# A graph layer on eight cores: 24 steps of the last block ride with the second group, and GpSimd makes the output rows

## What was changed

The first 24 steps of the last block are streamed as a fourth block beside the second group's three, in six chunks of 1,024 KB, and multiplied and summed with them; the sums for that block are folded by themselves and added into the last block's accumulator by two matmuls. xw is made for the other 40 steps only. The second group's last chunk of two steps isn't added on VectorE: TensorE multiplies it from the ring by the column of ones. The degree matmuls now stand behind the first chunk of the last block and the neighbour products behind its second (before: behind the sixth and the second). The output rows of the first seven blocks come from GpSimd; a separate variance-plus-epsilon step takes the place of the step that made a shift; the last block's relu sum moves from ScalarE to VectorE.

```diff
-GROUPS = (4, 3, 1)
-STEPS = ((4,) * 16, (4,) * 16, (2, 2) + (4,) * 14 + (2, 2))
+SETS = (4, 3, 1)
+JOINT_STEPS = 24
+JOINT_BLOCKS = SETS[1] + SETS[LAST]
+GROUPS = (SETS[0], JOINT_BLOCKS, SETS[1], SETS[LAST])
+SET = (0, 1, 1, LAST)
+FROM = (0, 0, JOINT_STEPS, JOINT_STEPS)
+STEPS = ((4,) * 16, (4,) * 6, (4,) * 9 + (2, 2), (4,) * 9 + (2, 2))
+PART = 8
+X_PARTS = (NB - JOINT_STEPS) // PART
-DEGREES_AT = (None, 2, 5)
+DEGREES_AT = (None, 2, 0)
+SUMMED = GROUP_END[LAST - 1] - 1
...
 # GpSimd
+            for g in range(LAST):
+                pool.wait_ge(tail_step, step(g, "INV_STD"))
+                for k in own(g):
+                    last = pool.tensor_scalar(out_sb[:, k, :], y[:, k, :], moments[:, k, 0:1], inv_std[:, k:k + 1],
+                                              ALU.subtract, ALU.mult)
+                last.then_inc(out_made, 1)
 # ScalarE
-                act.wait_ge(tail_step, step(g, "MOMENTS"))
-                for k in own(g):
-                    last = nc.scalar.activation(std[:, k:k + 1], moments[:, k, 1:2], ACT.Sqrt, bias=eps_m[:, k:k + 1])
+                act.wait_ge(tail_step, step(g, "VAR"))
+                nc.scalar.activation(std[:, cols(g)], var_y[:, cols(g)], ACT.Sqrt).then_inc(std_made, 1)
-                act.wait_ge(tail_step, step(g, "SHIFT"))
-                for k in own(g):
-                    last = nc.scalar.activation(out_sb[:, k, :], y[:, k, :], ACT.Identity, bias=shift[:, k:k + 1],
-                                                scale=inv_std[:, k:k + 1])
-            nc.scalar.activation(relu[:, k, :], z[:, k, :], ACT.Relu, accum_out=relu_sum[:, :]).then_inc(relu_made, 1)
 # VectorE
+                    if c.steps < SUM_STEPS:
+                        dve.wait_ge(sums_folded, c.set * FOLDS + 1)
+                    to = part[:, 0:c.steps, 0:blocks, :]
+                    nc.vector.tensor_tensor(to, to, src, ALU.add).then_inc(chunk_summed, 1)
...
+                nc.vector.scalar_tensor_tensor(out=relu[:, k, :], in0=z[:, k, :], scalar=0.0, in1=ones_row[:, :],
+                                               op0=ALU.max, op1=ALU.mult,
+                                               accum_out=relu_sum[:, :]).then_inc(tail_step, 1)
...
             for c in CHUNKS[0:SUMMED]:
+                if c.steps < SUM_STEPS == CHUNKS[c.index - 1].steps:
+                    fold_sums(c.set, 0, c.index)
                 add_chunk(c)
+                if c.index + 1 == JOINT_END:
+                    fold_joint()
 # TensorE
+                if g == 1:
+                    pe.wait_ge(joint_copied, 1)
+                    nc.tensor.matmul(last_ps[:, 0:D], hT[g][:, SETS[g] * P:JOINT_BLOCKS * P], w_neigh, start=False,
+                                     stop=False, skip_group_check=True)
...
                 pe.wait_ge(sums_folded, (g + 1) * FOLDS)
...
+                    c = CHUNKS[SUMMED]
+                    for s in range(c.steps):
+                        for k in range(SETS[g]):
+                            at = s * c.cols + k * P
+                            last = nc.tensor.matmul(deg_ps[:, k:k + 1], ring[:, c.slot, at:at + P], ones[:, :],
+                                                    start=False, stop=True, skip_group_check=True)
                 last.then_inc(deg_made, 1)
+                if g == 1:
+                    pe.wait_ge(joint_folded, FOLDS)
+                    nc.tensor.matmul(last_ps[:, D:D + 1], sums[g][:, 0, SETS[g], :], ones[:, :], start=False,
+                                     stop=False, skip_group_check=True)
```

More of the change, by code:

```diff
@@ L16 @@
 LN_EPS = 1e-5
-GROUPS = (4, 3, 1)
-STEPS = ((4,) * 16, (4,) * 16, (2, 2) + (4,) * 14 + (2, 2))
[L21 to L24, removed]
+SETS = (4, 3, 1)
+LAST = len(SETS) - 1
+START = [sum(SETS[:g]) for g in range(len(SETS))]
+JOINT_STEPS = 24
+JOINT_BLOCKS = SETS[1] + SETS[LAST]
+GROUPS = (SETS[0], JOINT_BLOCKS, SETS[1], SETS[LAST])
+BASE = (START[0], START[1], START[1], START[LAST])
+SET = (0, 1, 1, LAST)
[3 more added lines that the diff above has]
+X_PARTS = (NB - JOINT_STEPS) // PART
 SLOTS = 14
@@ L32 @@
 TRANSPOSE_OWN_AT, SELF_PART_AT = 2, 3
-TURN_AT = (4, 5, 7, 9, 11, 12, 14, 16)
-PRODUCT_AT = (5, 6, 8, 10, 12, 13, 15, 17)
-START_LAST_AT = 23
+TURN_AT = (4, 6, 8, 10, 12)
+PRODUCT_AT = (5, 7, 9, 11, 13)
 NEIGHBOURS_AT = (None, 2, 1)
-DEGREES_AT = (None, 2, 5)
+DEGREES_AT = (None, 2, 0)
 ENDING_AT = 4
 CENTRE_AT = 3
-assert sum(GROUPS) == OWN and all(sum(s) == NB for s in STEPS) and max(GROUPS) * P <= BANK
-assert GROUPS[LAST] == 1 and PART * D <= BANK and OWN <= PART
+assert sum(SETS) == OWN and all(f + sum(s) in (JOINT_STEPS, NB) for f, s in zip(FROM, STEPS))
+assert SETS[LAST] == 1 and max(GROUPS) * P <= BANK and PART * D <= BANK and OWN <= PART
 F32 = mybir.dt.float32
@@ L53, in __init__ @@
         self.index, self.group, self.number, self.first, self.steps = index, group, number, first, steps
+        self.set = SET[group]
         self.cols = GROUPS[group] * P
@@ L63, in plan_chunks @@
     for g, steps in enumerate(STEPS):
-        for number, s in enumerate(steps):
-            chunks.append(Chunk(len(chunks), g, number, sum(steps[:number]), s, at))
+        for i, s in enumerate(steps):
+            number = sum(c.set == SET[g] for c in chunks)
+            chunks.append(Chunk(len(chunks), g, number, FROM[g] + sum(steps[:i]), s, at))
             at += chunks[-1].width
@@ L71 @@
 SLOT_WIDTH = max(c.width for c in CHUNKS)
[L72 to L79, removed]
+GROUP_END = [1 + max(c.index for c in CHUNKS if c.set == g) for g in range(len(SETS))]
+JOINT_END = 1 + max(c.index for c in CHUNKS if c.group == 1)
+SUMMED = GROUP_END[LAST - 1] - 1
+assert len(CHUNKS) <= SUMMED + SLOTS and CHUNKS[SUMMED].steps == 2
+HIDDEN_STEPS = ("DEG", "Z", "NORM_SQ", "RELU", "EPS_DEG", "M", "Y", "STATS", "EPS_M", "MOMENTS", "VAR", "INV_STD")
+LAST_STEPS = ("DEG", "Z", "EPS_DEG", "EPS_DEG_SQ", "NORM_SQ", "RELU", "CROSS", "OWN_VAR", "MEAN_SHARE", "SQUARES", "M", "REST",
               "MEAN", "Y", "Y_CENTRED", "INV_STD", "OUT")
-OWN_X_STEPS = ("STATS", "MOMENTS", "CENTRED", "SCALED", "VAR_EPS")
+OWN_X_STEPS = ("ONES", "STATS", "MOMENTS", "CENTRED", "SCALED", "VAR_EPS")
 def own_x(name):
@@ L110, in gnn_resnorm @@
         w_neigh_pair = sb("w_neigh_pair", [P, 2 * D])
-        sums = [sb(f"sums{g}", [P, SUM_STEPS * n * P]) for g, n in enumerate(GROUPS[:LAST])]
+        sums = [sb(f"sums{g}", [P, SUM_STEPS, n, P]) for g, n in enumerate((SETS[0], JOINT_BLOCKS))]
         x_pairs = sb("x_pairs", [P, PART // 2, P])
-        xw = sb("xw", [P, NB, D + 1])
+        xw = sb("xw", [P, NB - JOINT_STEPS, D + 1])
         xT = sb("xT", [D + 1, OWN, P])
-        hT = [sb(f"hT{g}", [P, n * P]) for g, n in enumerate(GROUPS[:LAST])]
+        hT = [sb(f"hT{g}", [P, n * P]) for g, n in enumerate((SETS[0], JOINT_BLOCKS))]
         z_self = sb("z_self", [P, OWN, D])
@@ L129, in gnn_resnorm @@
         moments = sb("moments", [P, OWN, nc.vector.BN_AGGR_DIM])
+        var_y = sb("var_y", [P, OWN])
         std = sb("std", [P, OWN])
         inv_std = sb("inv_std", [P, OWN])
-        shift = sb("shift", [P, OWN])
         out_sb = sb("out_sb", [P, OWN, D])
@@ L148, in gnn_resnorm @@
         y_centred = sb("y_centred", [P, D])
+        ones_row = sb("ones_row", [P, D])
         hT_ps = [ps(f"hT_ps{g}", [P, BANK]) for g in range(LAST)]
@@ L179, in gnn_resnorm @@
         sums_folded = sem("sums_folded")
+        joint_folded = sem("joint_folded")
+        joint_copied = sem("joint_copied")
         deg_made = sem("deg_made")
@@ L193, in own @@
         def own(g):
-            return range(BASE[g], BASE[g] + GROUPS[g])
+            return range(START[g], START[g] + SETS[g])
         def cols(g):
-            return slice(BASE[g], BASE[g] + GROUPS[g])
+            return slice(START[g], START[g] + SETS[g])
         def zn(g, k):
@@ L202, in zn @@
                 return last_ps[:, 0:D]
-            return zn_ps[g][:, (k - BASE[g]) * D:(k - BASE[g] + 1) * D]
+            return zn_ps[g][:, (k - START[g]) * D:(k - START[g] + 1) * D]
         block = ctx.enter_context(nc.Block())
@@ L221, in _ @@
             sp.wait_ge(out_made, LAST)
-            sp.dma_start(out[:, 0:BASE[LAST], :], out_sb[:, 0:BASE[LAST], :]).then_inc(out_stored, 16)
+            sp.dma_start(out[:, 0:START[LAST], :], out_sb[:, 0:START[LAST], :]).then_inc(out_stored, 16)
             sp.wait_ge(tail_step, step(LAST, "OUT"))
@@ L270, in copy_hT @@
                 act.wait_ge(chunk_multiplied, GROUP_END[g])
-                nc.scalar.activation(hT[g][:, :], hT_ps[g][:, 0:GROUPS[g] * P], ACT.Copy).then_inc(hT_copied, 1)
+                nc.scalar.activation(hT[g][:, 0:SETS[g] * P], hT_ps[g][:, 0:SETS[g] * P],
+                                     ACT.Copy).then_inc(hT_copied, 1)
+                if g == 1:
+                    joint = slice(SETS[g] * P, JOINT_BLOCKS * P)
+                    nc.scalar.activation(hT[g][:, joint], hT_ps[g][:, joint], ACT.Copy).then_inc(joint_copied, 1)
             def make_norm(g):
```

(117 more changed lines are left out.)

6 lines of the change are left out of this document (removed).

## The computation

```python
# x: (8192, 64), adj: (8192, 8192) of zeros and ones, W: (128, 64), b: (64,), all float32
deg = jnp.clip(jnp.sum(adj, axis=1, keepdims=True) + 1.0, 1.0, None)
h_neigh = (adj @ X + X) / deg
z = jnp.concatenate([X, h_neigh], axis=1) @ W + b
out = jax.nn.relu(z)
norm = jnp.linalg.norm(out, axis=1, keepdims=True)
return layernorm(x + out / jnp.maximum(norm, L2_EPS))   # eps 1e-5
```

## Where the time went without the edit

| what | value |
|---|---|
| time, median of 3 (range) | 124.5 us (124.11 to 124.91) |
| profiled execution: its time, its span on core 0 | 124.08 us, 122.4 us |
| spans of the 8 cores | 118.0 to 122.4 us |
| granted clock, core 0 and core 1 | 0.975 and 1.000 |
| PE, DVE, ACT, POOL busy (core 0) | 71%, 62%, 16%, 1% |
| HBM read, whole span | 35.72 MB, 294 GB/s read and written |

### Its profile

The page is one execution under the profiler, slowest core; times in us unless marked ns, Lnnn a source line. Parts: engine busy times, 40 slices in busy tenths (PEclk is TensorE's granted clock), DMA queues, the critical chain, the costliest instruction groups (busy, mean ns, idle before and its releaser), DMA issues.

```text
span 122.4 us, 1926 instructions; the slowest of 8 cores (118.0 to 122.4 us)
## 1 busy us (share of the span) xinstructions
PE 86.6 (71%) x676; PEld 46.5 (38%) x676; DVE 75.6 (62%) x116; ACT 19.2 (16%) x44; POOL 1.0 (1%) x9
## 2 busy tenths in 40 slices
PE   0000069999999998989969999958545777972930
PEld 0000023447364353436424467423112315962930
DVE  2000044769596667866859786999976788274053
ACT  0000500031132111113211230000022201003211
POOL 3000000000000000000000000000000000000000
PEclk9999999999999999999999999999999999999595
DMA  3988999999999999999999999999999999994200
GB/s 86 249 248 263 332 329 329 329 351 332 340 332 340 361 332 329 332 345 340 346 326 347 355 339 340 338 313 357 339 321 303 331 287 360 339 294 165 83 0 11
DMA packets 7785, 36.10 MB, mean 295 GB/s; under 512 B 992, under 2 KB 1760, under 8 KB 5600
## 3 DMA queue, kind: packets, MB, share of 16 engines
q1 hardware_dynamic: 7632, 35.92, 88.3%
q10 hardware_dynamic: 144, 0.07, 0.6%
HBM read 35.72 MB, written 0.26 MB: 294 GB/s over the span
## 4 chain that ended last, share of the span: by engine, by line
SPq 57%; DMA 23%; PE 10%; issue 5%; DVE 2%; ACT 0%; DVEq 0%; ACTq 0%
SPq L218 56%; DMA ring<-adj 23%; PE last_ps L508 8%; PE hT_ps L497 1%; PE zn_ps L576 1%; PE deg_ps L588 1%; ACT hT L271 0%; SPq L211 0%; SPq L216 0%; SPq L215 0%; DVE z L431 0%; DVE out_sb L471 0%; DVE square L437 0%; DVE y L463 0%; DVE y_centred L466 0%
## 5 line engine op out<-in xcount | busy, mean ns | idle before, releaser
L497 PE MATMUL hT_ps<-ring,x_sb 128*64 128x512 f32 (+1 forms) x256 | 56.4, 566 | 27.6 <-DMA ring<-adj 27.6
L320 DVE TENSOR_TENSOR sums<-sums,ring 128x2048 f32<-128x2048 f32 (+1 forms) x28 | 56.7, 2025 | 17.4 <-DMA ring<-adj 17.3
L497 PEld LDWEIGHTS hT_ps<-ring,x_sb 128*64 128x64 f32 x256 | 17.9, 139 | 53.3 <-issue 50.4
L316 DVE TENSOR_TENSOR sums<-ring 128x1024 f32<-128x1024 f32 (+1 forms) x4 | 4.3, 1088 | 16.1 <-DMA ring<-adj 16.1
L508 PE MATMUL last_ps<-xw,ring 128*64 128x65 f32 x256 | 10.0, 245 | 3.0 <-issue 3.0
L508 PEld LDWEIGHTS last_ps<-xw,ring 128*64 128x64 f32 x256 | 9.6, 160 | 3.5 <-issue 3.3
L541 PEld LDWEIGHTS z_self_ps<-w_neigh_pair,x_pairs 128*128 128x128 f32 x64 | 7.8, 191 | 4.7 <-issue 4.7
L541 PE MATMUL z_self_ps<-w_neigh_pair,x_pairs 128*128 128x128 f32 x64 | 9.1, 285 | 0.0
L265 ACT ACTIVATE xw<-z_self_ps 128x512 f32<-128x512 f32 x8 | 4.8, 600 | 21.1 <-PE z_self_ps L541 21.1
L262 ACT ACTIVATE x_pairs<-last_ps 128x512 f32<-128x512 f32 x8 | 4.8, 596 | 11.3 <-PE last_ps L526 11.3
L526 PEld LDWEIGHTS last_ps<-identity,x_sb 128*128 128x128 f32 x32 | 3.4, 141 | 6.3 <-issue 6.3
(11 more groups left out here) (63 smaller groups left out, 31.7 us busy)
## 6 DMA issues: line engine op xcount, KB each, us to landing
ring<-adj SPq DMA_DIRECT2D x16, 1024.0 KB, 32.7
ring<-adj SPq DMA_DIRECT2D x16, 768.0 KB, 28.7
ring<-adj SPq DMA_DIRECT2D x14, 256.0 KB, 11.8
x_sb<-x SPq DMA_DIRECT2D x1, 2048.0 KB, 11.2
ring<-adj SPq DMA_DIRECT2D x4, 128.0 KB, 15.3
out<-out_sb SPq DMA_DIRECT2D x1, 224.0 KB, 2.7
params_sb<-params ACTq DMA_DIRECT2D x1, 64.0 KB, 11.4
out<-out_sb SPq DMA_DIRECT2D x1, 32.0 KB, 1.5
```

What stands on the lines that cost most here:

```text
L316: nc.vector.tensor_tensor(to, src[:, 0:half], src[:, half:c.width], ALU.add).then_inc(chunk_summed, 1)
L320: nc.vector.tensor_tensor(part[:, :], part[:, :], src, ALU.add).then_inc(chunk_summed, 1)
L497: last = nc.tensor.matmul(hT_ps[g][half * D:(half + 1) * D, 0:c.cols], x_sb[:, j, :], ring[:, c.slot, s * c.cols:(s + 1) * c.cols], start= ...
```

## On the chip

Run time went up by 3.4%.

The kernel with the change takes 128.58 us (median of 6, 127.97 to 129.87) against 124.66 us (median of 6, 124.11 to 126.94) for the kernel before on the same chip. It is slower: the ratio is 1.031 by the two medians, and 1.0336, 95% interval 1.027 to 1.0401, by means without the kernel before's one slower execution (126.94 us). The profiled execution took 128.04 us; its cores span 123.2 to 126.5 us (before 118.0 to 122.4), and their mean granted clocks are 0.948 to 0.983 (before 0.975 to 1.000).

What follows compares the result with a forecast made beforehand. The prediction took the DMA queues to bound the stream and the slowest core's TensorE wait and lowered clock to make its excess; 124.5 - 0.4 = 124.1 us, no change, range 122.3 to 126.2.

Steps and rivals of the forecast that it cites:

- The stream is bound by the DMA and doesn't change: Adjacency stream: DMA queues bind, share 1.02 at 335 GB/s in 104 to 108 us; same bytes, no stream time removed.
- The second group's end moves back, and its folds end near 108.0 us: Second group's end: 24 x 64 KB later, about 4.6 us; core 0's last large chunk at 103.7, folds near 108.0 us.
- Degrees about 2.4 us, neighbour products ready near 112.2, TensorE done at 116.4, VectorE's ending at 116.9: After core 0's folds: 18 degree records, one chunk, neighbour products, then 128 records at 32 ns and VectorE's 4.6 us ending.
- The long idle time is filled and the clock holds: Slowest core, last stretch: TensorE's 3.03 us wait is filled, its clock no longer falls to 0.50; gain some 0.6 us.
- Typical cores lose 1 to 2 us but stay below the slowest: Cores other than the slowest, whole kernel: 1 to 2 us later, yet still ending before the slowest core.
- The strongest way to slower: Folds wait ahead of last chunks brings clock to 0.50; 128 records cost 2 us more, 126.3 us; slower by over 1%: 0.28.
- GpSimd's rows and their store overlap the last tail: Kernel's end: GpSimd's output rows and store run beside the last tail, which gains one VectorE operation, loses a ScalarE wait.
- The small terms of the sum: Moved steps: 24 x 64 KB, about 4.6 us at 335 GB/s; slowest core's gain some 0.6 us, entered as 0.4.

## Afterwards

### Why the prediction was wrong

The main cause of the measured outcome, 128.58 against 124.66 us, is TensorE's clock. With the change it falls to half (1.2 GHz) on all eight cores just as the second group's degrees, the neighbour products and the last block's last 128 records come, and stays there for 3 to 10 us. With nothing altered but the degree matmuls' width, 128 columns of ones streamed in place of one, the clock held at 1.00 on all eight cores until TensorE was done and the kernel took 123.63 us, on a chip where the kernel before took 122.86 us. On that chip the change with its output rows back on ScalarE, whose clock fell as the change's does, took 126.22 us, 2.6 us more; the change itself was not timed there, but its own ratio (1.031 by medians on the first chip, 1.040 on another) would put it at 126.7 to 127.8 us. So the clock is worth 2.6 to about 4 us, an estimate from these times. What is left is, as the timelines suggest, the order of the work: 0.8 us against the median of the kernel before on that chip, in which a core mostly loses its clock at the end as well, and 3.6 us against its one execution there in which no core's mean clock was under 0.984 (120.01 us).

Point by point:

- *The stream is bound by the DMA and doesn't change.* Right: the DMA share in 104 to 108 us is 1.02 before and after.
- *The second group's end moves back, and its folds end near 108.0 us.* Near: 108.06 us on the slowest core of the run with 128 columns; in the change 107.8 to 109.8 on the eight cores, and 109.3 on core 0, for which it was forecast.
- *Degrees about 2.4 us, neighbour products ready near 112.2, TensorE done at 116.4, VectorE's ending at 116.9.* These are right for a full clock: the slowest core of the run with 128 columns, with the folds' end where it was forecast, shows 2.2 us for the degrees, 112.1, 116.1 and 116.8 us. In the change the same steps on the slowest core end at 112.0 (degrees), 114.9 and 121.6 us.
- *The long idle time is filled and the clock holds.* This is the step that failed. The forecast took the clock's fall on the kernel before's slowest core, behind 3.03 us of idle time, as the result of long idle time alone. With the change no idle time in the ten microseconds ahead of the fall is above 1.3 us on any of the eight cores, and on core 5 TensorE is idle for only 0.24 us in 107 to 109 us and not at all from there to the fall at 112.3 us; the clock falls all the same. On the slowest core the stretch from the first degree matmul to the last record took 12.6 us where it takes 7.9 us at full clock.
- *Typical cores lose 1 to 2 us but stay below the slowest.* Too small. At full clock the median core went from 118.6 to 121.2 us, 2.6 us; folds, degrees and neighbour products now stand in front of the last 128 records, which would explain it. In the kernel before, one slow core hides most of that in the time. So even with the clock held the sum missed: 0.8 us slower by medians, not 0.4 us faster.
- *The strongest way to slower: the wait for the folds brings the clock down, 128 records cost 2 us more, 126.3 us.* Right in kind, wrong in the trigger and in size. The fall catches the degrees and the neighbour products too and costs 4.7 us on the slowest core (12.6 against 7.9 us). And the wait isn't what sets it off: with 128 columns the clock held behind 1.50 us of it, and when the change was profiled again on another chip three cores came to the degrees without that wait and lost their clock all the same.
- *GpSimd's rows and their store overlap the last tail.* Right: on the slowest core the seventh block's rows were done at 121.66 us and their store was issued at 121.74, while the eighth block's tail ran from 121.67 to 124.77 us. Beside the first group's rows VectorE's additions took 1,760 ns, and 1,756 ns with the rows on ScalarE.
- *The small terms of the sum.* 24 steps of 64 KB at 335 GB/s are 4.7 us, not 4.6, and the gain of 0.6 us on the slowest core enters the sum as 0.4 without a reason. Neither bears on a miss of more than 4 us.

The Trainium skill, "TensorE: Matmul & The Clock Gate", section "HAM oscillation — how this bites in real kernels", describes waits for data between bursts of matmuls after which the next burst starts at the lower clock. The trace before agrees in the main: on its core 0 the clock fell to 0.50, though only 0.6 us into the records behind 3.03 us of idle time. In the change the fall comes without such a wait on core 5, and there the measurement decides: the lack of long idle gaps did not keep the clock.

Two things stay open. What in the stretch sets the fall off isn't settled: with six one-column degree records in place of 18, behind a longer wait (2.54 us), it fell too (126.01 us against 126.63 for the change on the same chip), and with the degrees put five chunks later it fell on seven cores, on the slowest behind a wait for a chunk (129.53 us), while on the eighth the 18 one-column records ran at full clock. So neither the wait for the folds nor the one-column records alone are shown to set it off, though making the records wider kept the clock. And whether GpSimd has a part, by the estimate 0.5 to 1.6 us, wasn't resolved.

### What to carry to other kernels

A change that moves TensorE work out of the last stretch can leave waits and small matmuls just before the work that sets the end, and the clock can fall there; read the granted clock of that stretch, not the busy share, which here stood at 2.00 of 2.00 us at half clock. A plan's sum by durations at full clock should be priced a second time with that stretch at half clock. And look at the median core as well as the slowest one: here one slow core of the kernel before hid that the change costs the median core 2.6 us even at full clock.

### What the runs showed of the hardware

- Making 18 matmul records wider, 128 columns in place of one, cost about 0.1 us (0.91 and 1.50 us against 0.80 and 1.48 us at full clock) and kept the granted clock at 1.00 on all eight cores, where with one column it fell to 0.50 on all eight.
- On the slowest core the 128 last records took 6.25 us, most of them at half clock, against 3.96 us at full clock, and the clock came back only towards their end, 10 us after it fell; on the other cores it came back after 3 to 10 us. TensorE showed itself busy throughout.
- With six matmuls of 512 columns added around the degrees, the clock still fell on three of the eight cores, within those matmuls.
- GpSimd's row of 128x64 took 1.9 us each (7.67 us for four) beside VectorE's additions, and 0.57 us (1.70 for three) where VectorE stood idle; VectorE's additions kept their 1.76 us. The Trainium skill, "SBUF — State Buffer", section "Who interferes with whom", says that a VectorE operation with two inputs in SBUF contends with a GpSimd operation that reads SBUF; the trace agrees, and here GpSimd alone paid.
